# Attention scores in four single-head slots a key block, with the output copy on ScalarE and the maxima turned earlier

**Profiler page.** The page is one execution under the profiler, slowest core; times in us unless marked ns, Lnnn a source line. Parts: engine busy times, 40 slices in busy tenths (PEclk is TensorE's granted clock), DMA queues, the critical chain, the costliest instruction groups (busy, mean ns, idle before and its releaser), DMA issues. The chain is left out here.

```text
span 1827.3 us, 35244 instructions
## 1 busy us (share of the span) xinstructions
PE 1661.8 (91%) x11344; PEld 1012.8 (55%) x11345; DVE 1157.3 (63%) x1711; ACT 850.8 (47%) x1613; POOL 316.1 (17%) x512
## 2 busy tenths in 40 slices
PE   5897999999997999697899799999999999998988
PEld 5564666666664789443899444444444444444435
DVE  5762222222222577585656779999999999998963
ACT  3411222222222332342444067777777777776771
POOL 0002222222222343001730101111111111111100
PEclk9998999999998999798899689999999999999999
DMA  5621111111112121366653444444344444445523
GB/s 177 236 75 32 43 46 46 46 46 43 46 43 79 51 60 55 105 244 228 164 169 114 75 76 79 79 78 78 79 78 79 78 78 78 78 89 97 127 82 122
DMA packets 107181, 168.08 MB, mean 92 GB/s; under 512 B 22949, under 2 KB 70309, under 8 KB 106701
## 3 DMA queue, kind: packets, MB, share of 16 engines
q1 hardware_dynamic: 89100, 132.52, 28.2%
q0 software_dynamic: 10560, 28.85, 6.6%
q10 hardware_dynamic: 7424, 5.35, 0.9%
HBM read 119.59 MB, written 46.55 MB: 91 GB/s over the span
## 5 line engine op out<-in xcount | busy, mean ns | idle before, releaser
L1760 ACT ACTIVATE prob<-ps_attn 128x512 f32<-128x512 f32 x1024 | 555.8, 595 | 236.4 <-PE ps_attn L1686 161.5
L1790 DVE TENSOR_REDUCE top<-ps_attn 128x2 f32<-128x1024 f32 x512 | 601.1, 1218 | 67.0 <-PE ps_attn L1662 36.1
L1679 PE MATMUL ps_attn<-q_stack,k_stack 54*128 54x512 f32 (+3 forms) x1408 | 261.3, 412 | 40.9 <-ACT prob L1760 17.7
L1679 PEld LDWEIGHTS ps_attn<-q_stack,k_stack 54*128 54x128 f32 x1408 | 119.2, 186 | 307.9 <-ACT prob L1760 262.5
L1699 PE MATMUL ps_attn<-prob,v_stage 128*32 128x512 f32 x2048 | 276.3, 612 | 2.6 <-DVE o_stage L1840 2.6
L1655 PE MATMUL ps_attn<-k_stack,q_stack 52*128 52x512 f32 (+3 forms) x1408 | 218.1, 387 | 18.8 <-DVE top L1790 6.4
L966 DVE TENSOR_TENSOR hidden<-silu,ps_routed 128x512 f32<-128x512 f32 x72 | 49.5, 687 | 217.0 <-PE ps_routed L894 217.0
L1655 PEld LDWEIGHTS ps_attn<-k_stack,q_stack 52*128 52x128 f32 x1408 | 130.8, 195 | 41.9 <-DVE top L1790 22.9
L894 PE MATMUL ps_routed<-wg,rows_t 128*128 x288 | 137.5, 600 | 0.9 <-ACT rows_t L933 0.5
L903 PE MATMUL ps_routed<-wd,hidden_t 128*128 x576 | 136.2, 379 | 1.0 <-DVE hidden_t L971 1.0
L894 PE MATMUL ps_routed<-wu,rows_t 128*128 x288 | 135.8, 594 | 0.0
(11 more groups left out here) (289 smaller groups left out, 2450.1 us busy)
## 6 DMA issues: line engine op xcount, KB each, us to landing
k_stack<-k_dram SPq DMA_DIRECT2D x192, 128.0 KB
y_rows_dram<-y_rows SPq DMA_DIRECT2D x72, 128.0 KB, 1.7
xn_rows_dram<-xn_stage SPq DMA_DIRECT2D x64, 128.0 KB, 1.7
wi_raw<-in_wi SPq DMA_DIRECT2D x8, 1024.0 KB, 5.3
wo_raw<-in_wo SPq DMA_DIRECT2D x8, 1024.0 KB, 7.8
q_dram<-qk_part SPq DMA_DIRECT2D x16, 512.0 KB, 2.8
k_dram<-qk_part SPq DMA_DIRECT2D x16, 512.0 KB, 3.8
q_stack<-q_dram SPq DMA_DIRECT2D x64, 128.0 KB
```

The lines of the kernel that those rows point to most:

```text
L1679: last = T.matmul(ps[:, banks[h], a - half * 512:b - half * 512], ks[s][tile, side, kb * P:(kb + 1) * P].bitcast(F22), qs[s][tile, a:b].bi ...
L1760: nc.scalar.activation(prob[kb % 2][:, c, :], ps[:, SCORE_BANKS[u % 3], :], ACT.Exp, scale=UNIT[c % 2]).then_inc(exp_ready, 1)
L1790: V.reduce_max(top[:, half, :, qb], ps[:, 2 * half:2 * half + 2, :], AX.X).then_inc(s1_read, 1)
```

**Starting point.**

| | before |
|---|---|
| time, median of 3 (lowest to highest) | 1832.44 us (1831.56 to 1833.96) |
| profiled execution: its time, its span | 1829.11 us, 1827.3 us |
| TensorE matmul busy (PE) | 1661.8 us, 91% |
| VectorE busy (DVE) | 1157.3 us, 63% |
| ScalarE busy (ACT) | 850.8 us, 47% |
| GpSimd busy (POOL) | 316.1 us, 17% |
| 1200 to 1300 us: PE, DVE, ACT busy | 94.76, 90.70, 75.96 us |
| 1200 to 1300 us: granted TensorE clock | 1.00 |

**Computes.**

```python
qkv = (x @ Wqkv + bqkv).reshape(B, L, 3, n_heads, head_dim)
q, k, v = (qkv[:, :, 0], qkv[:, :, 1], qkv[:, :, 2])
scores = jnp.einsum('bqhd,bkhd->bhqk', q, k) / math.sqrt(head_dim)
scores = scores + slopes[None, :, None, None] * bias[None, None]   # bias = -|i - j|
probs = jax.nn.softmax(scores, axis=-1)
out = jnp.einsum('bhqk,bkhd->bqhd', probs, v).reshape(B, L, D)
return out @ Wout + bout
```

**Change tried.** A key block becomes four slots. Slot c holds one key-major unit (one head, one half) and, on the other half of TensorE's rows, one head of a query-major unit, their matmuls issued alternately. The wait for a free bank and the signal to ScalarE are for each unit of one head. The query-major units run 10 ahead in place of 8, their halves ordered so that both units of a slot cross the diagonal or neither does. The copy of the output out of PSUM moves from VectorE to ScalarE, ahead of the second key block of the next pair. Two of the three small operations on the maxima move to GpSimd (as a multiplication and a subtraction, with one more multiplication); the turn comes one key block after the join. The sync engine loads the stack three pairs ahead in place of four, after sending the maxima. The two adds of expert rows are put behind key blocks 5 and 6. The programs of ScalarE and GpSimd are written out in place of a loop.

```diff
-LEAD = 8
+LEAD = 10
...
             def body(p, s):
                 maxima(p + 1, (s + 1) % RING)
-                sp.wait_ge(pv_done, p * QT + QT + 2)
-                load(p + RING, s)
+                sp.wait_ge(pv_done, p * QT + 2)
+                load(p + RING - 1, (s + RING - 1) % RING)
                 store(p, s)
...
+            def negate(p):
+                pool.wait_ge(topmost_ready, p + 1)
+                if p > 0:
+                    pool.wait_ge(turned, p)
+                nc.gpsimd.tensor_scalar(negated[:], topmost[:], -1.0, None, ALU.mult)
+                nc.gpsimd.tensor_scalar(neg[:, :, 0, :], topmost[:], -1.0, None, ALU.mult).then_inc(high_ready, 1)
+                pool.wait_ge(high_ready, p + 1)
+                nc.gpsimd.tensor_tensor(neg[:, :, 1, :], negated[:], neg[:, :, 0, :], ALU.subtract).then_inc(neg_ready, 1)
...
-                second(p, s, kb, 0)
-                for d, u in ahead(kb, more):
-                    if u == 0:
-                        pe.wait_ge(stack_loaded[(p + d) % RING], ((p + d) // RING + 1) * STACK_LOADS)
-                    first(p + d, (p + d) % RING, u)
-                second(p, s, kb, 1)
+                units = ahead(kb, more)
+                for half in range(2):
+                    if units:
+                        d, u = units[half]
+                        if u == 0:
+                            pe.wait_ge(stack_loaded[(p + d) % RING], ((p + d) // RING + 1) * STACK_LOADS)
+                        pe.wait_ge(s1_read, reusable((p + d) * UNITS + u))
+                    for h in range(2):
+                        c = kb * 4 + half * 2 + h
+                        pe.wait_ge(exp_ready, score_free(p, c))
+                        for step in range(4):
+                            key_major(p, c, step)
+                            if units:
+                                query_major(p + d, u, 1 - h, step)
...
+            def keep_output(p):
+                act.wait_ge(pv_done, p * QT + QT + 2)
+                act.wait_ge(o_stored[p % 2], (p // 2) * STORES + STORES)
+                nc.scalar.copy(osb[p % 2][:], ps[:, 6, :]).then_inc(o_read, 1)
+
+            for p in range(PAIRS):
                 for kb in range(QT):
+                    if kb == 1 and p > 0:
+                        keep_output(p - 1)
                     for c in range(4):
                         u = kb * 4 + c
-                        if c % 2 == 0:
-                            act.wait_ge(s2_done, (p * SCORES + u) // 2 + 1)
+                        act.wait_ge(s2_done, p * SCORES + u + 1)
...
-            def keep_o(p, s):
-                dve.wait_ge(pv_done, p * QT + QT + 2)
-                dve.wait_ge(o_stored[s % 2], (p // 2) * STORES + STORES)
-                V.tensor_copy(osb[s % 2][:], ps[:, 6, :]).then_inc(o_read, 1)
...
                 for kb in range(1, QT):
                     maxima(p, s, kb, more)
-                add_expert_rows(p, s % 2)
+                    if kb == 5:
+                        add_first_rows(p, s % 2)
+                    if kb == 6:
+                        add_second_rows(p, s % 2)
```

More of the change, by code:

```diff
@@ L1418, in attention @@
         prob = [m.sb(f"prob{n}", [P, 4, 512]) for n in range(2)]
-        top = m.sb("top", [P, 2, 2, QT])
+        top = [m.sb(f"top{n}", [P, 2, 2, QT]) for n in range(2)]
         topmost = m.sb("topmost", [P, 2, QT])
+        negated = m.sb("topmost_negated", [P, 2, QT])
         neg = m.sb("neg_top", [P, 2, 2, QT], F22)
@@ L1499, in _ @@
                 sp.sem_inc(o_stored[s], STORES)
-            for p in range(1, RING):
+            for p in range(1, RING - 1):
                 load(p, p)
@@ L1570, in _ @@
                 maxima(p + 1, s + 1)
+                sp.wait_ge(pv_done, p * QT + 2)
                 if s == 0:
+                    load(p + RING - 1, RING - 1)
                     load_inverse(2)
-                sp.wait_ge(pv_done, p * QT + QT + 2)
-                load_rows(s)
+                else:
+                    load_rows(s - 1)
+                if s == RING - 2:
+                    sp.wait_ge(pv_done, p * QT + QT + 2)
+                    load_rows(s)
                 store(p, s)
@@ L1618, in body, with unit_of @@
                     stage(p + 1, (s + 1) % 2)
-            over_pairs(pool, body)
+                    negate(p + 1)
+            negate(0)
+            for p in range(PAIRS):
+                body(p, p % RING, p // RING, PAIRS - 1 - p)
+        def unit_of(u):
+            qb, n = u // 2, u % 2
+            kb = (qb - LEAD // 2) % QT
+            return qb, (qb // 4 + kb // 4 + n) % 2
         def first_ranges(qb, half):
@@ L1629, in first_ranges @@
                 out.append((1, max(cut, lo), hi))
-            return out
+            return out[::-1]
         def second_ranges(kb, half):
@@ L1646, in _, with query_major @@
             pe.sem_inc(pv_done, 2)
[L1648 to L1664, removed]
+            def query_major(p, u, h, step):
+                s, (qb, half) = p % RING, unit_of(u)
+                bank = ps[:, 2 * (u % 2) + h, :]
+                ranges, diagonal = first_ranges(qb, half), half == qb // 4
+                if step < len(ranges):
+                    side, a, b = ranges[step]
+                    tile = head_rows(h, 0, FIRST_ROWS)
+                    mm = T.matmul(bank[:, a - half * 512:b - half * 512], qs[s][tile, qb * P:(qb + 1) * P].bitcast(F22),
+                                  ks[s][tile, side, a:b].bitcast(F22), start=step == 0, stop=True, skip_group_check=True)
+                elif diagonal and step >= 2:
+                    tile = head_rows(h, 0, ROW_TILE)
+                    at, after = qb % 4 * P, slice((step - 2) * ROW_TILE, P)
+                    mm = T.matmul(bank[:, at + after.start:at + P], tri_q[tile, step - 2, :], tri_k[s][tile, step - 2, after],
+                                  start=False, stop=True, skip_group_check=True)
+                if h == 0 and step == (3 if diagonal else len(ranges) - 1):
+                    mm.then_inc(s1_done, 1)
             def score_free(p, u):
@@ L1669, in score_free @@
                 return p * SCORES + before + 1 + EXP_BASE
[L1671 to L1688, removed]
@@ new lines, in key_major @@
+            def key_major(p, u, step):
+                s, kb, half, h = p % RING, u // 4, u // 2 % 2, u % 2
+                bank = ps[:, SCORE_BANKS[u % 3], :]
+                ranges, diagonal = second_ranges(kb, half), half == kb // 4
+                if step < len(ranges):
+                    side, a, b = ranges[step]
+                    tile = head_rows(h)
+                    mm = T.matmul(bank[:, a - half * 512:b - half * 512], ks[s][tile, side, kb * P:(kb + 1) * P].bitcast(F22),
+                                  qs[s][tile, a:b].bitcast(F22), start=step == 0, stop=True, skip_group_check=True)
+                elif diagonal and step >= 2:
+                    tile = head_rows(h, 0, ROW_TILE)
+                    at, upto = kb % 4 * P, slice(0, (step - 1) * ROW_TILE)
+                    mm = T.matmul(bank[:, at:at + upto.stop], tri_k[s][tile, step - 2, :], tri_q[tile, step - 2, upto],
+                                  start=False, stop=True, skip_group_check=True)
+                if step == (3 if diagonal else len(ranges) - 1):
+                    mm.then_inc(s2_done, 1)
@@ L1690, in values, with first @@
+            def first(p, u):
+                pe.wait_ge(s1_read, reusable(p * UNITS + u))
+                for step in range(4):
+                    query_major(p, u, 1, step)
+                    query_major(p, u, 0, step)
             def values(p, s, kb):
@@ L1728, in _ @@
             for u in range(UNITS):
-                first(0, 0, u)
+                first(0, u)
             pe.wait_ge(tables_loaded, TABLES)
@@ L1732, in _ @@
             for u in range(LEAD):
-                first(1, 1, u)
+                first(1, u)
             for p in range(PAIRS):
@@ L1750, in _ @@
             act.sem_inc(exp_ready, EXP_BASE)
-            def body(p, s, turn, more=2):
+            act.sem_inc(o_read, 1)
+            def keep_output(p):
+                act.wait_ge(pv_done, p * QT + QT + 2)
+                act.wait_ge(o_stored[p % 2], (p // 2) * STORES + STORES)
+                nc.scalar.copy(osb[p % 2][:], ps[:, 6, :]).then_inc(o_read, 1)
+            for p in range(PAIRS):
                 for kb in range(QT):
+                    if kb == 1 and p > 0:
+                        keep_output(p - 1)
                     for c in range(4):
                         u = kb * 4 + c
-                        if c % 2 == 0:
-                            act.wait_ge(s2_done, (p * SCORES + u) // 2 + 1)
+                        act.wait_ge(s2_done, p * SCORES + u + 1)
                         if c == 0:
@@ L1761, in body @@
                                              scale=UNIT[c % 2]).then_inc(exp_ready, 1)
-            over_pairs(act, body)
+            keep_output(PAIRS - 1)
```

(41 more changed lines are left out.)

**Estimate beforehand.** It took a loop through two engines, 2.80 us per key block, as the bound where the change acts. Sum: 1832.4 - 17 - 11 + 2.4 + 3 = 1810 us; predicted 1812 us, range 1788 to 1838.

**Outcome.** Change in run time: +5.5%.

The changed kernel takes 1932.43 us (median of 4 runs, 1932.08 to 1937.46), the kernel before 1833.2 us beside it: 1.0547 times as long (95% interval 1.0525 to 1.0568), 99 us slower. The profiled execution took 1932.08 us, its span is 1930.3 us, 103.0 us more than before.

What follows compares the result with a forecast made beforehand.

Steps and rivals of the forecast that it cites:

- the key block: Loop through TensorE and ScalarE, 2.80 us a block, stays; single-head units start the first exponential 0.07 us sooner, 17 us in all.
- the edge between two pairs: Block at the pair's edge loses 0.37 us to the maxima's transfer; joining and turning them earlier removes it, 11 us.
- the longer lead: Cost before the first pair: two more maxima in front of it, 2.4 us, hardly given back at the end.
- the copy of the output: Cost on ScalarE once a pair: about 0.55 us, mostly in idle time; charged 0.1 us a pair, 3 us.
- The sentence on the other side: Unequal-width matmuls issued alternately overlap worse, 0.1 us more in each of 256 blocks: 1853 us; slower by over 0.2%: 0.17.
- VectorE relieved: Taking the copy and two small operations off VectorE, which ended few waits, gains nothing.

Runs made afterwards that it cites:

- run 10: Not a follow-up run: "run" is a verb here; the query-major units run 10 ahead in place of 8 in the changed kernel.

**Why the prediction was wrong.**

Forecast were 1812 us and a range of 1788 to 1838; measured were 1932.43 us against 1833.2 us.

**The main cause: the stack of key and query rows is loaded too late, behind the maxima.** The change lets the sync engine load the stack that is three pairs on, after it has sent the maxima of the next pair, where before it loaded the one four pairs on. In the changed kernel a stack lands 16 us after its first issue, and it is wanted at the fourth key block of the next pair, one block sooner than before, since the query-major units run 10 ahead in place of 8. The turn that releases the next send, and so the next load, comes behind the first maxima of that very stack, where before it came ahead of them. So the load waits for the turn, the turn for the maxima, the maxima for the load: a ring of events. Each pair takes the ring's length, 25.3 us (21.6 from send to unit, 3.65 from unit to send), and not the 22 us that its eight blocks need. With the sync engine's order of before put back, and all else changed, the kernel took 1824.62 us; the order alone is worth 108 us. With only VectorE's turn put ahead of the two maxima, so that the ring is no longer closed within one pair, it took 1853.37 us; there TensorE still waited for a stack in 15 pairs between 1200 and 1600 us, 24.2 us in all. The four pairs near the end lose 42 us of the 99: there the sync engine first waits 13 us for reciprocals between the maxima and the load, and for the next two pairs issues their transfers ahead of the load. With the late load alone in the kernel before, those four pairs took 116.5 us instead of 96.3.

**The step that failed** is one that the sum did not have. The prediction counted the key block, the edge between two pairs, the longer lead and the copy of the output, and said nothing of the load: that it was now issued behind the sends and wanted within a pair stood in no term, which puts it at nothing without a reason. In the kernel before no engine waited for a stack between 1200 and 1700 us. The first issue of a stack there, and the first key-major matmuls of the block in which its first query-major unit comes, one pair and four blocks after the pair's edge at 1304.29 us:

```profile
1307.42 0.70 SPq L1385 DMA_DIRECT2D q_stack<-q_dram  x1
...
1338.44 0.50 PE L1679 MATMUL ps_attn<-q_stack,k_stack 54*128 54x512 f32 x2
```

So some 31 us lay between issue and use; less the 16 us of the changed kernel that is a reserve of about 15 us, an estimate from these rows, and the change spent it. The sentence on the other side looked for the danger in unequal matmul widths (1853 us); that was not it.

**The key block: mechanism and size held.** The prediction said that the loop of first scores, first exponential, fourth score unit and value product stays and that only the first exponential starts earlier, 0.07 us a block. In the run with the load put back and the maxima sent ahead of the output's stores, a pair takes 21.96 us, so a block takes 2.74 us, 0.06 below the 2.80 us of the block read before. Means over the undisturbed blocks of both kernels agree: the first exponential follows its matmuls by 0.60 us where it was 0.68, and the rest of the block is unchanged (2.14 us in both).

**The pair's edge: half right.** The prediction had 0.37 us of each pair lost to the transfer of the maxima, and said that turning them earlier removes it. The loss was real: a pair took 22.91 us before, 0.38 us more than eight undisturbed blocks of 2.816 us. The cure was not enough. With only the load put back, the maxima were turned at 1314.83 and sent at 1318.33, since load and stores stood ahead of them on the sync engine, and a pair of 22.63 us still lost 0.7 us to its edge. With the sends moved ahead of the stores the edge went and the time fell from 1824.62 to 1813.22 us. The changed kernel itself does send at the turn; its pairs do not show it, as the wait for the stack hides it.

**VectorE relieved, worth nothing:** held as far as the runs show. In the run with the load put back and the sends ahead of the stores, the earlier first exponential and the edge that went make up the whole gain of a pair (8 x 0.075 and 0.35 of 0.95 us).

**Costs.** The first exponential of the attention starts at 1046.08 us with the load put back, 1044.77 before: 1.3 us for the longer lead, where 2.4 us were charged. For the copy on ScalarE 0.1 us a pair was charged; it takes 586 ns, and the block that holds it took 2.71 to 2.76 us, as the others: nothing.

**The clock** fell to 1.2 GHz at 20 of the 24 pauses of TensorE between 1100 and 1700 us and made one step of the ring 0.78 us longer (4.43 against 3.65 us) where the low clock covered the whole step, 0.3 us on the mean of 24 pairs. It is a consequence, and the smaller part; no run here shows its share by itself. With the load put back it is 1.00 from 1200 to 1600 us.

Without the late load the prediction's number nearly comes out: the run with the load put back and the sends moved ahead of the stores took 1813.22 us. That is in part luck. The forecast's terms add up to 1810 us, and 1812 was said without a reason for the 2 us; the 25 pairs gave 23.9 us, the costs were smaller than charged, and the four pairs near the end took 4.6 us more than before, which stood in no term. The changed kernel is another kernel.

**What to carry to other kernels.**

When a change moves a transfer nearer to its use, write down its time from first issue to landing (here 16 us) and the event that lets it be issued, and look whether that event depends on the transfer's own user: if so, the loop has a length, and the period is that length as soon as it exceeds the work. A queue of issues on one engine is part of such loops: 13 loads, 8 sends and 8 stores took 7, 5.3 and 3.6 us of the sync engine here, and an output's stores ahead of a wanted send cost 11 us in all. An engine for which nobody waits has a reserve, not a price of zero: measure the reserve before spending it.

**What the runs showed of the hardware.**

- A stack of 1.3 MB, issued as 13 transfers, landed 16 us after its first issue and 9.1 us after the end of its last (1303.27 to 1312.38). The bytes are worked out from the page's issues (two heads of 128 + 64 + 3 x 128 + 48 KB, and 64 KB).
- Issuing alone took the sync engine 0.66 us a send of 2 KB (5.28 us for 8), about as long as the first load of a stack, of 128 KB (0.69 us), and longer than each of the next loads of 128 KB (1.29 us for three). The Trainium skill ("DMA: Bandwidth & Descriptors", section "Issuing engines are not separate DMA queues") calls the time on the sequencer usually small relative to the DMA itself. Here the issues of a stack took 6.9 of the 16 us to its landing, those of one pair fill 16 of 22 us of the sync engine, and the order among them decided 11 us between two runs; the measurement decides.
- In the changed kernel a pause of TensorE of 1.50 us was followed by a fall to 1.2 GHz within 4 us, over 8.1 us after its end; pauses of 0.55 and of 1.43 us (before 1337.70 and 1466.80 us) by none.
